# Turning the recurrence's output block by block, and building the mix weights on the Pool engine, in a fused GRU, FFN, mixing and MLP kernel

## What was changed

The finished x of block n-1 (`xo`) is turned by two PE transposes in slots 10 and 11 of block n (`f_TX`), and DVE copies the result from PSUM into the tile `result` in slot 12 (`turned`); the last two blocks are turned after the recurrence. In the last MLP block of each batch POOL adds the running sum `hm` to `result`, and DVE's `residual` adds the product of `linear2` to that, in place of PE's identity products. The norms `cinv` are written to a DRAM tensor and read back spread over all partitions; POOL multiplies the weights `cwn` of all eight batches during blocks 1 to 8, where DVE and the `norms` products made them before. `cinv_diag`, `norms`, `first_mix` and DVE's `mix_weights` are gone.

```diff
@@ -129,13 +129,12 @@
         betc = sb("betc", [P, 3, K2])
         wcol = sb("wcol", [P, K2])
         cw = sb("cw", [P, K2, D])
-        cwb = sb("cwb", [P, 2, K2, D])
-        cwn = sb("cwn", [P, 2, K2, D])
+        cwn = sb("cwn", [P, B, K2, D])
         csq = sb("csq", [P, K2, D])
         ysq = sb("ysq", [P, K2, B])
         cnorm = sb("cnorm", [P, K2 * B])
         cinv = sb("cinv", [P, K2 * B])
-        cinv_diag = sb("cinv_diag", [P, B, K2, P])
+        cinv_row = sb("cinv_row", [P, D * B])
         x1 = sb("x1", [P, 4, K2, 2 * D])
         hm = sb("hm", [P, 2, K2, 2 * D])
         yn = sb("yn", [P, 2, 4, D])
...
@@ -235,13 +230,15 @@
         f_x = [sem(f"x_rows{i}") for i in range(2)]
         f_st = [sem(f"x1_stored{i}") for i in range(2)]
-        (nps, cwn_ok, cps, hm_ok, l1_ps, sq_ok, rs_ok, yn_ok, tps, g_ok, l2_ps) = (
+        (cps, hm_ok, l1_ps, sq_ok, rs_ok, yn_ok, tps, g_ok, l2_ps) = (
             [sem(f"m_{n}{i}") for i in range(2)] for n in
-            ("nps", "cwn", "cps", "hm", "l1", "sq", "rs", "yn", "tps", "g", "l2"))
+            ("cps", "hm", "l1", "sq", "rs", "yn", "tps", "g", "l2"))
         h2 = [sem(f"m_h2_{i}") for i in range(2)]
-        cwb_ok = sem("m_cwb")
+        cwn_ok, cinv_st, cinv_ld = sem("m_cwn"), sem("m_cinv_st"), sem("m_cinv_ld")
         last_var, last_pow = sem("last_var"), sem("last_pow")
         last_t2 = sem("last_t2")
+        xt_ps, xt_ok = sem("xt_ps"), sem("xt_ok")
+        hx_ok = [sem(f"m_hx{i}") for i in range(2)]
         m_early = [sem(f"m_early{i}") for i in range(4)]
         m_x = [sem(f"m_x{i}") for i in range(4)]
         yn_act = [sem(f"m_yn_act{i}") for i in range(2)]
...
@@ -290,6 +287,13 @@
                 sp.dma_start(lstage[s][:, 0, :], la[i]).then_inc(lsem, 16)
                 sp.dma_start(lstage[s][:, 1, :], lbT[i]).then_inc(lsem, 16)
+
+            sp.wait_ge(cn_pow, 1)
+            sp.dma_start(norms.rearrange("(k p b) -> p k b", k=K2, p=P),
+                         cinv[:, :].rearrange("p (k b) -> p k b", k=K2)).then_inc(cinv_st, 16)
+            sp.wait_ge(cinv_st, 16)
+            sp.dma_start(cinv_row[:, :],
+                         norms.rearrange("(a n) -> a n", a=1).broadcast_to([P, D * B])).then_inc(cinv_ld, 16)
             def load_x(n, par):
                 sp.dma_start(xt[:, par, :], xrows[bass.ds(n * TOK, TOK), :]).then_inc(f_x[par], 16)
...
@@ -433,9 +437,23 @@
                 pool.tensor_scalar(to_int[:, layer:layer + 1], c[3], 127.0, c[1], ALU.mult,
                                    ALU.mult).then_inc(fs["st2"] if layer else fs["st1"], 1)
+            def mix_weights(bt):
+
+                for k in range(K2):
+                    pool.tensor_scalar(cwn[:, bt, k, :], cw[:, k, :], y_feat[:, k, bt:bt + 1], None, ALU.mult)
+                pool.drain()
+                inv = cinv_row[:, :].rearrange("p (o b) -> p o b", b=B)[:, :, bt]
+                for k in range(K2):
+                    l = pool.tensor_tensor(cwn[:, bt, k, :], cwn[:, bt, k, :], inv, ALU.mult)
+                l.then_inc(cwn_ok, 1)
+
             for n in range(NBLK - 1):
                 stats(n, 0, D)
                 stats(n, 1, H)
+                if n == 1:
+                    pool.wait_ge(cinv_ld, 16)
+                if 1 <= n <= B:
+                    mix_weights(n - 1)
             for layer in range(2):
                 pool.wait_ge(last_var, layer + 1)
                 pool.tensor_tensor(st[:, layer, 1:2], st[:, layer, 0:1], neg_half[:, 0:1], ALU.pow).then_inc(last_pow, 1)
...
@@ -448,6 +466,12 @@
                     pool.tensor_scalar(mvar[:, a, :], mvar[:, a, :], 1e-5, None, ALU.add)
                     pool.drain()
                     pool.tensor_tensor(mrs[:, a, :], mvar[:, a, :], neg_half[:, 0:4], ALU.pow).then_inc(rs_ok[a], 1)
+                    if n % 3 == 2:
+                        pool.wait_ge(h2[a], 6 * (n // 3) + 4)
+                        pool.wait_ge(xt_ok, NBLK)
+                        for m in range(2):
+                            out_m = res[2 * (n // 3) + a][:, m, :]
+                            pool.tensor_tensor(out_m, out_m, hm[:, a, m, :], ALU.add).then_inc(hx_ok[a], 1)
         @block.tensor
...
@@ -528,6 +552,8 @@
                     pe.wait_ge(fs["q2"], 4 * n + h // 2 + 1)
                 if h == 0:
                     pe.wait_ge(fs["u"], 4 * n + 4)
+                if h == 4:
+                    if_prev(xt_ok, min(n, NBLK - 2))
                 l = pe.transpose(Fh[half][:, c * P:(c + 1) * P], q2[:, h * P:(h + 1) * P], ident_bf[:, :])
                 if c == 3:
                     l.then_inc(fs["TQ2"], 1)
...
@@ -559,7 +585,19 @@
                 for h in TQ2.get(slot, ()):
                     f_TQ2(n, h)
+            def f_TX(n, m, c=0):
+
+                l = pe.transpose(F[1][:, c + m * P:c + (m + 1) * P], xo[:, n % 2, m * P:(m + 1) * P], ident32[:, :])
+                if m == 1:
+                    l.then_inc(xt_ps, 1)
+
             def ffn_early(n, slot):
+                if slot == 10 and n > 0:
+                    pe.wait_ge(fs["o"], n)
+                    pe.wait_ge(fs["u"], 4 * n + 3)
+                    f_TX(n - 1, 0)
+                elif slot == 11 and n > 0:
+                    f_TX(n - 1, 1)
                 for h in TQ2_EARLY.get(slot, ()):
                     f_TQ2(n, h)
...
@@ -710,15 +748,6 @@
                     fill_x(0, n, cols=REST)
                 fill_bias(0, gt, cols=REST)
-            def norms(bt, ks=range(K2)):
-
-                for k in ks:
-                    l = mm(norm_bank(bt)[:, k * P:(k + 1) * P], ones32[:, :], cinv_diag[:, bt, k, :], start=(k == 0))
-                if k == K2 - 1:
-                    l.then_inc(nps[bt % 2], 1)
-
-            LAST_NORMS = {1: (0, 0), 3: (0, 1), 4: (1, 0), 5: (1, 1)}
-
             def iteration(j, peeled):
                 for s in range(2 * BLK):
                     b, slot = s // BLK, s % BLK
...
@@ -754,11 +783,7 @@
                             fill_rest(8, GATE_Z)
                             fill_bias_p(0, slice(B, 32))
                         init_piece(s)
-                    if last_block:
-                        if slot in LAST_NORMS:
-                            bt, k = LAST_NORMS[slot]
-                            norms(bt, (k,))
-                    elif slot in X_SLOTS:
+                    if slot in X_SLOTS and not last_block:
                         i = X_SLOTS[slot]
                         fill_x(1 - b, i, start=i in (0, 4))
                     if s % CHUNK == CHUNK - 1:
...
@@ -800,9 +825,7 @@
                 a, pr, xs = bt % 2, bt // 2, bt % 4
                 if k == 0:
-                    pe.wait_ge(cwn_ok[a], pr + 1)
-                    if bt == 0:
-                        pe.wait_ge(cwn_ok[1], 1)
+                    pe.wait_ge(cwn_ok, bt + 1)
                     if pr:
                         pe.wait_ge(h2[a], 6 * pr)
                 if k == 0 and bt < 4:
...
@@ -812,7 +835,7 @@
                 for m in range(2):
                     for q in range(2):
                         l = mm(Y(a, m)[:, q * D:(q + 1) * D],
-                               x1[:, xs, k, q * D + m * P:q * D + (m + 1) * P], cwn[:, a, k, :],
+                               x1[:, xs, k, q * D + m * P:q * D + (m + 1) * P], cwn[:, bt, k, :],
                                start=(q == 0 and k == 0))
                     if k == 1:
                         l.then_inc(cps[a], 1)
...
@@ -827,7 +850,8 @@
             for slot in range(4):
                 ffn_end(NBLK - 2, slot)
             for slot in range(1, BLK):
-                ffn_early(NBLK - 1, slot)
+                if slot > 11:
+                    ffn_early(NBLK - 1, slot)
                 ffn(NBLK - 1, slot, BLK)
                 ffn_after_p(NBLK - 1, slot)
                 if slot == 8:
...
@@ -867,8 +891,8 @@
             def turn(a, pr, blk):
-                if blk == 0:
-                    pe.wait_ge(cwn_ok[a], pr + 1)
+                if a == 1 and pr == 0 and blk == 0:
+                    pe.wait_ge(xt_ok, NBLK)
                 for c in range(4):
                     if c < 2:
                         pe.wait_ge(yn_ok[a], 2 * (3 * pr + blk) + c + 1)
...
@@ -882,22 +906,16 @@
             def linear2(a, pr, blk):
                 bt = 2 * pr + a
                 pe.wait_ge(g_ok[a], 2 * (3 * pr + blk) + 2)
-                if blk == 2 and bt + 2 < B:
-                    norms(bt + 2)
                 for m in range(2):
                     for k in range(K2):
                         l = mm(Y(a, m)[:, :], wm[:, 2 * blk + 1, k, m * P:(m + 1) * P], g[:, a, k, :], start=(k == 0))
-                    if blk == 2:
-
-                        for q in range(2):
-                            for k in range(K2):
-                                o = q * D + k * P
-                                l = mm(Y(a, m)[:, o:o + P],
-                                       x1[:, bt % 4, k, q * D + m * P:q * D + (m + 1) * P], ident32[:, :])
```

(82 more changed lines are left out.)

## The program it belongs to

```python
# x: (8, 512, 256), cond_1024: (8, 256); B = 8, T = 512, D = 256
h = GRU(x, h0=cond_1024)              # 512 steps; every 4th step also h = tanh(h @ Wp + bp)
x = x + bitlinear_ffn(h)              # 256 -> 1024 -> 256, rms norm, 8 bit activations, ternary weights
# modulated mixing of the rows of x; x is read as (b, in_f, img_size), not turned
w = weight[:, :, :, 0] / 16 * cond_1024[:, None, :]            # (8, out, in)
w = w * rsqrt(sum(w * w, axis=2, keepdims=True) + 1e-8)        # one norm for each (b, out)
m = einsum('boi,bil->bol', w, x.reshape(8, 256, 512)).reshape(8, 512, 256)
# three blocks: h = linear(gelu(layernorm(linear(h)))) + h, linear = dequantised int4 + low rank
x = x + mlp(m)
```

## The kernel as it stood

| | |
|---|---|
| time, median of 3 runs | 1554.76 us (1554.74 to 1558.12) |
| profiled execution: own time, span | 1557.92 us, 1556.1 us |
| PE busy over the span | 1424.4 us (92%) |
| DVE, ACT, POOL busy over the span | 882.0, 729.0, 238.2 us |
| chain that ended last | PE 63%, ACT 17%, DVE 13%, issue 6% |
| 100 to 1000 us (recurrence): PE, DVE, POOL busy | 826.47, 569.58, 132.25 us |
| 1340 to 1400 us (batches): PE, DVE, ACT, POOL busy | 59.98, 14.49, 25.02, 8.16 us |
| 1400 to 1460 us (batches): PE, DVE, ACT, POOL busy | 59.98, 16.00, 25.02, 7.93 us |

### One profiled run, no edit

One profiled execution on the slowest core, in us unless ns is written; L12 is line 12 of the kernel. 1 busy time (PEld: TensorE's weight loads), 2 busy tenths in 40 slices (PEclk: granted clock), 3 DMA queues, 4 the chain that ended last, 5 costly groups with the idle time before them and its releaser, 6 DMA issues.

```text
span 1556.1 us, 57012 instructions
## 1 busy us (share of the span) xinstructions
PE 1424.4 (92%) x23051; PEld 1144.9 (74%) x23051; DVE 882.0 (57%) x5023; ACT 729.0 (47%) x3388; POOL 238.2 (15%) x634
## 2 busy tenths in 40 slices
PE   7888999999999999999999999999999987999998
PEld 7667777777777777777777777777777765667675
DVE  5666666666666666666666666666666663222222
ACT  2134555555545554555455555555555453443433
POOL 2301111111111111111111111111111111111111
PEclk9999999999999999999999999999999999999999
DMA  5110000000000000000000000000000011011000
GB/s 163 42 36 13 13 13 13 13 13 13 13 13 13 13 12 13 13 13 13 13 13 13 13 12 13 13 13 13 13 13 13 10 36 34 14 41 55 0 28 28
DMA packets 33086, 33.04 MB, mean 21 GB/s; under 512 B 3249, under 2 KB 30389, under 8 KB 32822
## 3 DMA queue, kind: packets, MB, share of 16 engines
q1 hardware_dynamic: 32822, 29.40, 6.0%
HBM read 20.97 MB, written 8.39 MB: 19 GB/s over the span
## 4 chain that ended last, share of the span: by engine, by line
PE 63%; ACT 17%; DVE 13%; issue 6%; POOL 0%; DMA 0%; POOLq 0%; SPq 0%; ACTq 0%; DVEq 0%
PE bank L456 59%; DVE rh_hi L1265 6%; ACT tr L986 4%; DVE h L1285 2%; ACT u_t L943 2%; ACT half_ring L996 2%; ACT cand_keep L994 2%; PE bank L531 2%; PE bank L878 2%; DVE h L1287 1%; ACT hp_hi L999 1%; ACT q2T L952 1%; DVE yo L1243 1%; ACT hp_half L1002 1%; ACT u_t L948 1%
## 5 line engine op out<-in xcount | busy, mean ns | idle before, releaser
L456 PEld LDWEIGHTS bank<-h,wpart 128*128 128x128 f16 x7104 | 262.0, 105 | 111.8 <-DVE h L1285 109.1
L456 PE MATMUL bank<-h,wpart 128*128 128x8 f16 x7104 | 326.2, 169 | 7.9 <-DVE h L1285 6.4
L456 PE MATMUL bank<-x_blk,wx 128*128 128x128 f32 (+2 forms) x792 | 276.8, 458 | 7.7 <-DMA wx<-in_Wh 7.7
L456 PE MATMUL bank<-rh_hi,wpart 128*128 128x8 f16 x4064 | 190.5, 170 | 96.7 <-DVE rh_hi L1265 96.7
L456 PEld LDWEIGHTS bank<-rh_hi,wpart 128*128 128x128 f16 x4064 | 147.5, 105 | 146.7 <-DVE rh_hi L1265 142.2
L456 PE MATMUL bank<-h_lo,wpart 128*128 128x8 f16 x3552 | 231.3, 171 | 0.4 <-DVE h_lo L1290 0.4
L456 PEld LDWEIGHTS bank<-x_blk,wx 128*128 128x128 f32 x792 | 199.3, 315 | 14.2 <-DMA wx<-in_Wh 7.7
L996 ACT ACTIVATE half_ring<-h 128x16 f32<-128x16 f32 x512 | 110.7, 216 | 210.8 <-DVE h L1287 210.8
L994 ACT ACTIVATE cand_keep<-bank 128x16 f32<-128x16 f32 x512 | 94.7, 185 | 233.3 <-PE bank L456 233.1
L1285 DVE TENSOR_TENSOR_SCAN h<-zero_z,cand_keep 128x32 f16<-128x32 f32 x512 | 116.2, 227 | 128.0 <-ACT cand_keep L994 112.5
L456 PEld LDWEIGHTS bank<-h_lo,wpart 128*128 128x128 f16 x3552 | 164.7, 106 | 4.4 <-DVE h_lo L1290 0.5
(11 more groups left out here) (181 smaller groups left out, 2338.0 us busy)
## 6 DMA issues: line engine op xcount, KB each, us to landing
x_blk<-in_xT SPq DMA_DIRECT2D x32, 128.0 KB, 2.3
xt<-in_xrows SPq DMA_DIRECT2D x32, 128.0 KB, 2.1
mixed<-xo SPq DMA_DIRECT2D x32, 128.0 KB, 1.7
out<-result SPq DMA_DIRECT2D x8, 512.0 KB, 3.0
x<-mixed SPq DMA_DIRECT2D x12, 256.0 KB, 3.9
hm<-in_qT SPq DMA_DIRECT2D x6, 256.0 KB
hm<-in_scT SPq DMA_DIRECT2D x12, 128.0 KB
x<-in_w1T SPq DMA_DIRECT2D x1, 1024.0 KB, 8.0
```

The lines of the kernel that those rows point to most:

```text
L456: return pe.matmul(o, l, r, start=start, stop=True, skip_group_check=True)
```

## Forecast, written ahead of the run

PE alone was taken to bound the batches, a PE, ACT and DVE chain the recurrence. Sum: 1554.8 - 16.5 + 2 + 0.5 - 0.5 = 1540.3 us; predicted 1540.5 us, range 1536.5 to 1546.5 us.

## Measured

The kernel needs nearly the same time, 0.39% less.

The changed kernel takes 1550.15 us (median of 7 runs, 1547.21 to 1551.35) against 1555.34 us of the kernel before in the same rounds (1554.53 to 1558.12). The ratio is 0.9961 with a 95% interval of 0.9949 to 0.9973: faster by 0.4%, where 1540.5 us, 0.9% less, was forecast, and outside the forecast range.

A forecast was written before the change was run, and what follows sets the result against it.

The forecast's parts named there:

- The batches lose 16.5 us: Behind the recurrence, PE-bound: 152 identity and norm instructions removed at 0.11 us each take off 16.5 us, 20.5 at most.
- no new wait of size: Last MLP block of a batch: without identities PE and normalised rows stay balanced, as in the other two blocks (1.9 us waits).
- Transposes of x in two steps of a block, and DVE's copies of them in a third: Recurrence, slots 10 to 12: each overflows its wait by 0 to 0.05 us; over 30 blocks 0 to 4 us, 2 taken.
- The last four transposes: After the recurrence: they hide behind the 3.2 us wait for the last rows of x.
- Contention with POOL: Recurrence: POOL stretching DVE's steps, named only together with the strided PSUM copies, 0.6 us or more in each of 30 blocks.
- the rival: Recurrence: strided PSUM copies and POOL contention cost 0.6 us or more per block, giving 1559 us; chance of slower 0.02.
- POOL has time for its sums in the batches: Batches: POOL's sums have eight microseconds until needed, and POOL is busy only 8 of 60 us.
- The norms' DMAs: Store and 1 MB broadcast ahead of an input load needed some 10 us later: cost 0 to 2 us, 0.5 taken.
- The DVE pieces gone from the first and last blocks: First and last blocks of the recurrence: removed DVE work gives under 1 us back, 0.5 in the sum.

## Review

### Why the prediction was wrong

The main cause of the measured outcome is that work moved to POOL stopped DVE. The recurrence runs as 32 blocks of 16 steps, and in blocks 2 to 9 POOL now makes the mix weights. Identity products and norms taken from PE brought 16.7 us behind the recurrence, and 9.8 us of them were lost again in those eight blocks. POOL's tensor_tensor of 128x256, which multiplies by the norms, lasts 0.85 us; a DVE operation with two SBUF inputs that falls into it ends 0.03 to 0.08 us after it. The two scans that make h are such operations and stand on the chain of every step: in one step of each block they took 0.63 and 0.88 us in place of 0.23 and 0.20. With these POOL products as a tensor_scalar of one SBUF input in the same place, and no shorter (0.95 us each), the kernel took 1542.45 us in place of 1550.15, and 7.9 of the 9.8 us were back (its weights then have other values). That run also left out a strided read of the norms, so that the second input alone does it is not shown. With DVE's copies a step earlier the kernel took 1549.0 us, so the copies aren't the cause.

Point by point:

- The batches lose 16.5 us, by 152 PE instructions at 0.11 us: right. From the first `linear1` to the end the time fell by 15.8 us, from the last tanh of the recurrence to the end by 16.7 us, and no new wait of size came. PE waited 1.8 us for the normalised rows, 1.9 before. The busy times of the same instructions, 20.5 us, would have been too much.
- Transposes of x in two steps of a block, and DVE's copies of them in a third, cost 0 to 4 us, 2 taken: the bounds held, at the low end (three times up to 0.05 us in 30 blocks would be 4.5, not 4). Blocks 10 to 31, which have both, got no longer; the steps with the transposes changed by less than 0.01 us. The copies took 0.38 us each, not 0.25, and still fitted, as DVE's idle time there is on no chain.
- The last four transposes hide in the wait for the last rows of x: right. That wait was 3.2 us before and 1.9 us after, and the stretch up to the first `linear1` got 0.8 us shorter.
- Contention with POOL: this is the step that failed. The sum had no term for it. It was named only in the rival, together with the copies, as 0.6 us in each of 30 blocks; measured were 1.2 us in each of 8 blocks and nothing from the copies. The prediction argued that POOL has time for its sums in the batches; of POOL's products inside the recurrence it asked neither when they run nor what DVE does meanwhile. The Trainium skill, "SBUF — State Buffer", section "Who interferes with whom", has the rule for DVE's two-input operations. The trace agrees with it for every 128x256 tensor_tensor of POOL. Under a tensor_scalar DVE was let go after about 0.5 of 0.95 us, and `rh_hi`, which makes PE's next input, lost 0.17 us a block to one.
- The norms' DMAs cost 0 to 2 us, 0.5 taken: right in kind. PE waited 2.0 us for the input behind the broadcast in the profiled execution and 0.4 to 0.6 us in three others; with these DMAs behind the input loads the wait was gone and the time 1548.52 us.
- The DVE pieces gone from the first and last blocks give 0.5 us: 0.37 us measured. Three steps, the 13th and 16th of block 1, where DVE had made its diagonal matrices, and the one behind them, are 0.10, 0.15 and 0.12 us shorter, in the four other executions as well within 0.02 us; block 31 gained no more than the blocks ahead of it.
- Blocks 10 to 31 gained 2.0 us together, about 0.1 us a block spread over all steps. Four other executions with the same code in these blocks gained 0.7 to 2.2 us, so at least a part is a difference between executions.

With the missing term the sum is 1540.3 + 9.8 = 1550.1 us, beside 1550.15 measured. That this fits so closely is in part luck: the sum starts from 1554.8 us, where the kernel before took 1555.34 us in these rounds, it has 2 us for transposes and copies that cost nothing, and it lacks 1.3 us of the DMA wait, 0.6 us by which the first step began later in the profiled execution, and the 2.0 us gained in blocks 10 to 31.

### What to carry to other kernels

Before work goes to POOL while DVE is on a chain, list the operations with two SBUF inputs of DVE, and POOL's large ones: a DVE operation of that kind waited for the end of a POOL tensor_tensor of 128x256 that it fell into, so such a product can cost up to its whole length per hit. Put POOL's products where DVE's next two-input operation is far off or off the chain, or give them one SBUF input where the arithmetic allows it (here it did not). Moving the same work from the 13th and 14th steps of a block to the 4th and 5th brought the kernel from 1550.15 to 1542.04 us; by the traces 5.6 us of that lie in the eight blocks. In a stage where PE is busy without a gap, price removed products by the spacing of their starts, not by their busy time.

### What the runs showed of the hardware

- A POOL tensor_tensor of 128x256 f32 (0.85 us, one input read with a stride of eight words) held DVE operations with two SBUF inputs to its own end: arriving 0.05, 0.16 or 0.30 us after its start they took 0.88, 0.72 and 0.63 us, arriving 0.57 and 0.65 us after it 0.32 and 0.37 us. Operations with an input in PSUM (0.47 us) weren't touched, nor were they (0.74 and 0.48 us) under a POOL tensor_tensor of 128x512.
- A POOL tensor_tensor of 128x1 f32 (0.56 us) held next to nothing: `rh_lo`, arriving 0.16 us after its start, kept 0.17 us, and a scan arriving 0.04 to 0.05 us after it took 0.22 us in place of 0.20.
- A POOL tensor_scalar of 128x256 (0.95 us) held two-input operations only to about 0.5 us after its start: `rh_lo`, arriving 0.07 us after it, took 0.43 us, `rh_hi`, arriving 0.15 us after it, 0.35 us, and such operations arriving after 0.5 us kept 0.18 us. Not every early one was held: the second scan, right behind the first and 0.06 to 0.08 us after POOL's start, kept 0.20 us in seven blocks; no run shows why.
- DVE operations with one SBUF input weren't free under a POOL tensor_scalar: `zero_z`, a tensor_scalar of 128x16 f32, arriving 0.71 us after its start, took 0.25 us in place of 0.17 and ended 0.03 us behind POOL, and `q`, of 128x256 f32, arriving 0.58 us after it, 0.50 us in place of 0.29.
- A DVE copy of 128x128 f32 out of PSUM into words spread 1 and 2 KB apart took 0.38 us.
